# Three heads interleaved at the start of a projection, and the first attention loads issued inside it

### Which function is being tuned?

```python
def block(x, ctx_512, g_xattn, g_ffn, Wq, w_kc_q, w_kc_kv, W_qr, W_kr, Wo, w1, w2):
    n = layernorm(x)
    q_big = einsum('bshk,hkq->bshq', (n @ Wq.T).reshape(32, 112, 16, 128), w_kc_q)   # 384 per head
    q_r = einsum('bshq,hqr->bhsr', rope(q_big), W_qr)                               # 64 per head
    kv_r = rope(ctx_512)
    k_r = einsum('bld,hdr->bhlr', kv_r, W_kr)
    attn = softmax(einsum('bhsr,bhlr->bhsl', q_r, k_r))
    ctx_lat = einsum('bhsd,hkd->bhsk', einsum('bhsl,bld->bhsd', attn, kv_r), w_kc_kv)
    x = x + tanh(g_xattn) * (merge_heads(ctx_lat) @ Wo.T)
    return x + tanh(g_ffn) * bitlinear(gelu(bitlinear(layernorm(x), w1)), w2)   # int8 rows, ternary weights
```

### What was edited?

In `project`, the first stretch takes three heads in turn (`HR = 3`) for each of the eight groups: 24 units instead of 16. The four transposes of the next group lie in three units at the positions given by `row_use`, ScalarE normalises a block one unit before its transpose, and VectorE's measuring is split over two units. The first tables are loaded earlier, three heads' weights are split before the units, and the fourth head's at units 23 and 24.

The buffer that held x rows and feed-forward weights now lives on through attention. At unit 100 the key tables, the raw keys of sequence 0 and query chunks 0 to 2 are loaded into it, and at unit 110 GpSimd rotates these keys. `attend` starts with what is there. Its four output-weight loads are issued at chunks 1 to 4 and the feed-forward weights at chunks 12 to 16.

```diff
-    units = [(h, g) for g in range(NG) for h in range(2)] + [(h, g) for h in range(2, H) for g in range(NG)]
+    units = [(h, g) for g in range(NG) for h in range(HR)] + [(h, g) for h in range(HR, H) for g in range(NG)]
-    PAIRED = 2 * NG
+    PAIRED = HR * NG
+    wvo_units = [(PAIRED + 6 * h + 2) | 1 for h in range(H)]
+    def row_use(u, pos):
+        g, k = u // HR + 1, u % HR
+        if g >= NG:
+            return None
+        if k != 1:
+            return ("x", g, k // 2 * 3) if pos == 1 else None
+        places = (1, 2) if u % 2 == 0 else (0, 1)
+        return ("x", g, 1 + places.index(pos)) if pos in places else None
...
# sync, in project
+            if u == EARLY_LOAD:   # 100
+                sp.wait_ge(w_tern, 4 * JOBS)
+                sp.wait_ge(spare_filled, use_number("w", JOBS - 1, 1) + 1)
+                sp.wait_ge(stage_kept[0], 16 * JOBS)
+                cos_k, sin_k, raw, tmp, chunks = key_views(shared)
+                sp.dma_start(cos_k, t["cos_k"][:, :, :]).then_inc(early["tables_got"], 16)
+                sp.dma_start(sin_k, t["sin_k"][:, :, :]).then_inc(early["tables_got"], 16)
+                sp.dma_start(raw, key_rows(t, 0)).then_inc(early["kv_got"], 16)
+                for n in range(3):
+                    last = units.index((CH * n + CH - 1, 0)) // 2
+                    sp.wait_ge(kept[0], 16 * (last + 1))
+                    sp.wait_ge(kept[1], 16 * (last + 1))
+                    sp.dma_start(chunks[:, n, :, :], query_rows(t, n)).then_inc(early["q_got"][n], 16)
# gpsimd, in project
-        for h in range(2):
+        for h in range(HR):
             split_wq(h)
             split_kc(h)
-            if u == NG:
-                split_kc(2)
-            if u == NG + 2:
-                split_wq(2)
+            if u == PAIRED - 1:
+                split_wq(HR)
+            if u == PAIRED:
+                split_kc(HR)
+            if u == EARLY_TURN:   # 110
+                pool.wait_ge(early["tables_got"], 32)
+                key_sines(nc.gpsimd, early, 0)
+                key_cosines(nc.gpsimd, early, 0)
# scalar, in project
-            if u + 2 < PAIRED and u % 2 == 0:
-                normalise(u // 2 + 1, 0)
-                normalise(u // 2 + 1, 1)
             spare(u, 1)
...
+            for pos in range(3):
+                if u + 1 < PAIRED and row_use(u + 1, pos):
+                    normalise(*row_use(u + 1, pos)[1:])
# vector, in project
-            if u + 4 < PAIRED and u % 2 == 0:
-                for b in range(GB):
-                    measure(u // 2 + 2, b)
-            if u + 4 < PAIRED and u % 2 == 1:
-                aggregate(u // 2 + 2)
+            if u // HR + 2 < NG:
+                if u % HR < 2:
+                    measure(u // HR + 2, 2 * (u % HR))
+                    measure(u // HR + 2, 2 * (u % HR) + 1)
+                if u % HR == 1:
+                    aggregate(u // HR + 2)
+                if u % HR == 2:
+                    invert(u // HR + 2)
# sync, in attend
-        load_kv(0)
...
-        load_q(0)
-        load_q(1)
-        load_kv(1)
-        load_q(2)
         load_q(3)
         load_res(0)
         load_res(1)
-        sp.dma_start(w["w1T"][:, :, :], t["w1T"][:, :, :]).then_inc(w_got, 16)
...
+        load_kv(1)
         for n in range(NCH + 6):
...
+            if n == 12:
+                sp.dma_start(w["w1T"][:, :, :], t["w1T"][:, :, :]).then_inc(w_got, 16)
...
# gpsimd, in attend (key_sines and key_cosines are the same four operations as sines and cosines)
-        sines(0)
-        cosines(0)
-        for c in range(CPB):
-            pool.dma_start(w["Wvo"][:, c * CH:(c + 1) * CH, :, :], ...
-        kv_rest(0)
         q_rest(0)
+        kv_rest(0)
         for n in range(NCH):
+            if 1 <= n <= CPB:
+                c = n - 1
+                pool.dma_start(w["Wvo"][:, c * CH:(c + 1) * CH, :, :], ...
```

More of the change, by code:

```diff
@@ L39 @@
 JOBS, W2JOBS = 8, 4
+EARLY_LOAD, EARLY_TURN = 100, 110
 X_STEPS, W_STEPS = 8, 3
@@ L87, in program @@
         bank = ctx.enter_context(nc.psum_tensor("bank", [P, 8, BANK], F32))
+        early = {name: ctx.enter_context(nc.semaphore(name)) for name in ("tables_got", "kv_got", "kv_step")}
+        early["q_got"] = [ctx.enter_context(nc.semaphore(f"q_got{i}")) for i in range(QS)]
+        early["stay"] = sb("rows_then_weights_then_keys", [P, 2 * GB * DM])
         with ExitStack() as s:
-            project(nc, t, s, ident, gate_x, bank)
+            project(nc, t, early, s, ident, gate_x, bank)
         w = {
@@ L98, in program, with key_views, query_rows, key_rows @@
             w["Wvo"] = s.enter_context(nc.sbuf_tensor("Wvo", [P, H, 2, DM], F32R))
-            attend(nc, t, w, s, ident, gate_x, bank)
+            attend(nc, t, w, early, s, ident, gate_x, bank)
         with ExitStack() as s:
             ffn(nc, t, w, s, ident, bank)
-def project(nc, t, s, ident, gate_x, bank):
+def key_views(stay):
+    cos_k, sin_k, raw, tmp = (stay[0:LP, i * DQ:(i + 1) * DQ].rearrange("p (j d) -> p j d", j=LJ) for i in range(4))
+    chunks = stay[:, 4 * DQ:4 * DQ + QS * CW].rearrange("p (q u s) -> p q u s", q=QS, u=CH)
+    return cos_k, sin_k, raw, tmp, chunks
+def query_rows(t, n):
+    b, c = n // CPB, n % CPB
+    g, k = b // GB, b % GB
+    return t["absorbed"][g * H + c * CH:g * H + (c + 1) * CH, :, k * S:(k + 1) * S].rearrange("h p c -> p h c")
+def key_rows(t, b):
+    return t["ctx_512"][b].rearrange("(p j) d -> p j d", j=LJ)
+def key_sines(pool, early, b):
+    cos_k, sin_k, raw, tmp, _ = key_views(early["stay"])
+    half = DC // 2
+    pool.wait_ge(early["kv_got"], b * 16 + 16)
+    pool.tensor_tensor(tmp[:, :, 0:half], raw[:, :, half:DC], sin_k[:, :, 0:half], ALU.mult)
+    pool.tensor_tensor(tmp[:, :, half:DC], raw[:, :, 0:half], sin_k[:, :, half:DC], ALU.mult).then_inc(early["kv_step"], 1)
+def key_cosines(pool, early, b):
+    cos_k, sin_k, raw, tmp, _ = key_views(early["stay"])
+    pool.wait_ge(early["kv_step"], b * 3 + 1)
+    pool.tensor_tensor(raw, raw, cos_k, ALU.mult).then_inc(early["kv_step"], 1)
+    pool.wait_ge(early["kv_step"], b * 3 + 2)
+    pool.tensor_tensor(raw, raw, tmp, ALU.add).then_inc(early["kv_step"], 1)
+def project(nc, t, early, s, ident, gate_x, bank):
     def sb(name, shape, dt=F32):
@@ L133, in project @@
     ident_b = sb("ident_b", [P, P], BF16)
-    shared = sb("rows_then_weights", [P, 2 * GB * DM])
+    shared = early["stay"]
     rows = shared[0:S, :].rearrange("p (q b d) -> p q b d", q=2, b=GB)
@@ L150, in project @@
     wq_got, kc_got = sem("wq_got"), sem("kc_got")
-    r_got, wo_got, kv_got = sem("r_got"), sem("wo_got"), sem("kvw_got")
+    r_got, wo_got, kv_got = [sem(f"r_got{i}") for i in range(HR)], sem("wo_got"), sem("kvw_got")
     kc_high, kc_done, wq_high, wq_done, wvo_high, wvo_kept = (
@@ L164, in project @@
     block = s.enter_context(nc.Block())
-    units = [(h, g) for g in range(NG) for h in range(2)] + [(h, g) for h in range(2, H) for g in range(NG)]
+    units = [(h, g) for g in range(NG) for h in range(HR)] + [(h, g) for h in range(HR, H) for g in range(NG)]
     NU = len(units)
-    PAIRED = 2 * NG
+    PAIRED = HR * NG
+    wvo_units = [(PAIRED + 6 * h + 2) | 1 for h in range(H)]
     def last_unit(h):
-        return PAIRED - 2 + h if h < 2 else PAIRED + (h - 1) * NG - NG - 1
-    wvo_units = [(PAIRED + 7 * h) | 1 for h in range(H)]
+        return PAIRED - HR + h if h < HR else PAIRED + (h - HR + 1) * NG - 1
+    def row_use(u, pos):
[6 more added lines that the diff above has]
+        return ("x", g, 1 + places.index(pos)) if pos in places else None
     def spare_use(u, pos):
-        if u < PAIRED:
-            if u + 2 < PAIRED and (u % 2, pos) in ((0, 1), (0, 2), (1, 0), (1, 1)):
-                return "x", u // 2 + 1, ((0, 1), (0, 2), (1, 0), (1, 1)).index((u % 2, pos))
         if pos == 0 and u % 2 == 0 and 6 <= u <= NU + 4:
             return "e", u // 2 - 3, None
-        if u < PAIRED or u >= NU:
+        if u < PAIRED:
+            return row_use(u, pos)
+        if u >= NU:
             return None
@@ L187, in spare_use @@
             return "wvo", wvo_units.index(u), None
-        if pos == 2 and g in (5, 7) and h - 2 < JOBS:
-            return "w", h - 2, (g - 5) // 2
+        if pos == 2 and g in (5, 7) and h - HR < JOBS:
+            return "w", h - HR, (g - 5) // 2
         return None
@@ L238, in load_r @@
                 sp.wait_ge(spare_filled, use_number("e", last_unit(h - HR) // 2) + 1)
-            sp.dma_start(Wr[:, h % HR, :], t["Wr"][h]).then_inc(r_got, 16)
+            sp.dma_start(Wr[:, h % HR, :], t["Wr"][h]).then_inc(r_got[h % HR], 16)
         def load_wo(h):
@@ L316, in _ @@
             load_x(1, b)
+        sp.dma_start(cos_q[:, :, :], t["cos_q"][:, :, :]).then_inc(table_in, 16)
+        sp.dma_start(sin_q[:, :, :], t["sin_q"][:, :, :]).then_inc(table_in, 16)
+        sp.dma_start(gate_x[:, :], t["g_xattn"].rearrange("(a b) -> a b", a=1).to_broadcast((P, 1))).then_inc(table_in, 16)
```

(94 more changed lines are left out.)

### Where does the old version spend its time?

How to read it: one execution, slowest core, us unless ns; L and a number is a source line. 1 busy time by engine, 2 the same in 40 slices (tenths; PEclk the granted TensorE clock), 3 DMA queues, 4 the chain that set the end, 5 groups by cost and what they waited for, 6 DMA issues and landing times. The chain is left out here.

```text
span 2214.8 us, 34686 instructions
## 1 busy us (share of the span) xinstructions
PE 2085.3 (94%) x11091; PEld 1633.8 (74%) x11120; DVE 1580.3 (71%) x3435; ACT 1127.9 (51%) x2623; POOL 1682.6 (76%) x1400
## 2 busy tenths in 40 slices
PE   5779999999999999579999999999999999969998
PEld 4556677676767677369998899899998999945554
DVE  6778888777777777356666676666766676659886
ACT  3333233233222222256666666666666666649996
POOL 2337777777765565578889888898889888839998
PEclk8899999999999999789999999999999999989999
DMA  4112332333211211551111121212211112011221
GB/s 126 54 34 102 110 105 94 97 89 102 75 67 61 85 59 43 175 195 43 51 51 51 48 56 47 60 39 61 51 51 47 53 51 56 24 53 48 68 64 47
DMA packets 146181, 154.68 MB, mean 70 GB/s; under 512 B 85562, under 2 KB 116820, under 8 KB 145108
## 3 DMA queue, kind: packets, MB, share of 16 engines
q1 hardware_dynamic: 143892, 144.09, 21.5%
q0 software_dynamic: 2112, 8.39, 1.1%
HBM read 95.81 MB, written 56.63 MB: 69 GB/s over the span
## 5 line engine op out<-in xcount | busy, mean ns | idle before, releaser
L913 POOL TENSOR_SCALAR probs<-probs,r_sum 112x375 f32<-112x375 f32 x512 | 629.1, 1237 | 113.7 <-DVE r_sum L1097 113.5
L398 POOL TENSOR_TENSOR rope<-rope,rope_sin 128x448 f32<-128x448 f32 x384 | 449.0, 1184 | 338.5 <-DVE rope_sin L670 273.6
L1091 DVE TENSOR_REDUCE neg_max<-bank 112x1 f32<-112x375 f32 x512 | 278.2, 543 | 162.1 <-PE bank L961 160.1
L1050 ACT CAST pT<-bank 125x336 fp32r<-125x336 f32 x512 | 225.2, 440 | 238.6 <-PE bank L969 238.2
L1102 DVE TENSOR_TENSOR pT<-bank,pT 125x336 fp32r<-125x336 f32 x512 | 256.1, 500 | 100.8 <-ACT pT L1050 96.5
L1042 ACT ACTIVATE probs<-bank,neg_max 112x375 f32<-112x375 f32 x512 | 297.2, 581 | 45.1 <-DVE neg_max L1091 30.8
L667 DVE TENSOR_TENSOR rope<-bank,cos_q_sb 128x448 f32<-128x448 f32 x384 | 237.2, 618 | 66.0 <-PE bank L406 65.6
L969 PE MATMUL bank<-ident,probs 112*125 112x112 f32 x1536 | 248.0, 270 | 2.5 <-DVE pT L1102 1.5
L969 PEld LDWEIGHTS bank<-ident,probs 112*125 112x125 f32 x1536 | 241.9, 190 | 5.1 <-POOL probs L913 4.2
L542 ACT CAST q_high<-bank 128x448 fp32r<-128x448 f32 x128 | 68.0, 531 | 312.6 <-PE bank L406 312.6
L404 PE MATMUL bank<-xT,WqT 128*128 128x448 f32 x512 | 200.8, 392 | 14.7 <-DVE xT L613 10.4
(11 more groups left out here) (135 smaller groups left out, 4703.7 us busy)
## 6 DMA issues: line engine op xcount, KB each, us to landing
absorbed_scratch<-absorbed SPq DMA_DIRECT2D x128, 224.0 KB, 2.1
QC<-absorbed_scratch SPq DMA_DIRECT2D x128, 224.0 KB, 2.7
rows_then_weights<-in_L_ffn_w SPq DMA_DIRECT2D x8, 1024.0 KB, 5.5
wvo_scratch<-wvo_parts SPq DMA_DIRECT2D x16, 512.0 KB, 2.9
Wvo<-wvo_scratch POOLq DMA_DIRECT2D x4, 2048.0 KB, 18.1
rows_then_weights<-in_x SPq DMA_DIRECT2D x32, 224.0 KB, 2.6
x_rows<-in_x SPq DMA_DIRECT2D x28, 256.0 KB, 4.6
x_scratch<-x_rows SPq DMA_DIRECT2D x28, 256.0 KB, 2.1
```

The costliest lines, as they stand in the source:

```text
L398: nc.gpsimd.tensor_tensor(rope[:, v % RS, j, :], rope[:, v % RS, j, :], rope_sin[:, j, :], ALU.add).then_inc(summed, 1)
L913: nc.gpsimd.tensor_scalar(probs[:, m % PR, :], probs[:, m % PR, :], r_sum[:, 1, m % CH:m % CH + 1], None, ALU.mult).then_inc(scaled, 1)
L1050: nc.scalar.copy(pT[:, n % 2, 0, :, u, :], probs_out(m)).then_inc(p_high, 1)
L1091: nc.vector.tensor_reduce(neg_max[:, m % CH:m % CH + 1], score_in(m), AX.X, ALU.max, negate=True).then_inc(maxed, 1)
```

### How fast was the old version?

| what | value |
|---|---|
| time, median of 3 | 2211.32 us (2208.03 to 2216.3) |
| profiled execution | 2216.61 us, span 2214.8 us, mean granted TensorE clock 0.977 |
| TensorE (PE) busy | 2085.3 us, 94% |
| weight loads (PEld) | 1633.8 us, 74% |
| GpSimd (POOL) busy | 1682.6 us, 76% |
| VectorE (DVE) busy | 1580.3 us, 71% |
| ScalarE (ACT) busy | 1127.9 us, 51% |

### Faster or slower?

New time over old: 0.9761, so faster.

The kernel after takes 2160.34 us (median of 4, 2156.75 to 2161.54); the kernel before, beside it, 2212.99 us. The ratio is 0.9761, 95% interval 0.9738 to 0.9784: 52.65 us less. The two profiled executions took 2216.61 and 2160.73 us; that of before lies 3.6 us above its median, so up to that much of a difference between the two traces is not the change's.

A forecast was written before the change was run, and what follows sets the result against it. TensorE was held to be nearly full except in the projection's first stretch and the change of phase. 2211 - 18 - 21 + 3 = 2175 us, shaded to 2178 because VectorE may return part of the first term; range 2155 to 2198.

The forecast's parts named there:

- the two places: The projection's first stretch and the change of phase to attention, where TensorE is short of work: 18 and 21 us to gain.
- spreads the transposes: Projection's first stretch: four transposes over three units instead of two give each more matmul work to hide behind; no separate size.
- I expect half of the 35 us back: 18 us: Projection's first stretch, 55 to 200 us: of 35 us lost to gaps and a lower clock, 18 us come back.
- The first reason given for this step: First stretch, 55 to 180 us: normalising one unit ahead should remove the transposes' 8.7 us wait for ScalarE's normalisation.
- the two that it counted: Transposes' waits, 55 to 180 us: 8.7 us for ScalarE's normalisation, 9.3 us for VectorE to empty the spare bank.
- The warning that VectorE has little room: VectorE, already 81% busy in steady projection, has little room and may return part of the first stretch's 18 us.
- The predicted way to a slower time: VectorE delays transposes, three units take 35 us, the first stretch loses some 35 us; near 2226 us; chance of slower 0.03.
- The change of phase: From projection to attention: keys and three query chunks already on chip save about 13 and 8 us, together 21 us.
- the two waits that the prediction counted: TensorE's waits at attention's start: 14.7 us for first rotated keys, about 13 to go; 24.7 for query parts, about 8.
- The cost term: Key rotation inside the projection and the later split of the fourth head cost about 3 us.

### Why was the prediction right, and which of its terms was mis-sized?

**The direction and the two places were right.** The forecast was 2178 us (2155 to 2198); the kernel takes 2160.3 us against 2213.0, ratio 0.9761 (0.9738 to 0.9784). All of the gain lies in the projection's first stretch and at the start of attention, where TensorE had been short of work.

**The main cause is the first stretch, which gave twice the 18 us predicted.** The kernel after leads by 37.0 us at unit 24 (ScalarE's copy of that unit's projected query begins at 194.63 against 231.62 us). Two edits carry it. Of the first the prediction said that it spreads the transposes and so gives each more matmul work to hide behind; the added work counted, the spreading hardly. The second edit it did not see at all:

- *The third head.* With two heads again and all else as after, the kernel took 2179.3 us instead of 2160.3. A plain unit, one without preparation of x, takes 6.4 us; the preparation for a group of sequences cost 5.2 us over plain units with two heads and 2.6 us with three. It is the extra unit that counts, not the spreading of the transposes: with all four bunched in the first two of the three units the kernel took 2163.5 us, and the preparation 2.9 us a group. The waits fit this: with more work between two groups, the engines that pass a block on (TensorE, ScalarE, VectorE, then TensorE again) are more nearly done when the next group needs it. TensorE's idle time between 20 and 180 us, which holds the preparation of all seven groups past the first, fell from 29.8 us with two heads to 17.4 us with three and the transposes bunched, and to 13.2 us with them spread; its waits for the spare bank, through which every transpose passes, were 11.7, 4.4 and 1.9 us.
- *VectorE's order.* With nothing but this edit (two blocks measured in each unit, the scale worked out ahead of the rotation instead of behind it) the kernel before took 0.9948 of its time (0.9928 to 0.9969): 11.5 us less. A group of two units fell from 20.6 to 18.5 us, and between 20 and 180 us ScalarE's waits for the scale fell from 12.4 to 0.8 us and TensorE's for the normalisation behind it from 15.6 to 4.0 us.

In the traces VectorE's order alone brings unit 24 forward by 16.2 us, and three heads instead of two by another 20.3 us: together 36.5 of the 37.0.

**The step that failed was "I expect half of the 35 us back: 18 us".** The 35 us were what the prediction held to be lost between 55 and 200 us, at the steady stretch's 974 matmul records in 200 us, or 4.87 per us. The step was mis-sized in two ways. Preparation runs from the start, not from 55 us on: between 20 and 55 us TensorE got through 138 records instead of 100, some 8 us (114 and 124 records, 3 to 5 us, in two other kernels with the same first stretch). And between 55 and 200 us, 127 more records, or 26 us, came back rather than 18. That the total still fell inside the range is partly luck: this term was 19 us too small, and the forecast as a whole 17.7 us too long.

**The first reason given for this step was mostly wrong.** It was that normalising one unit ahead removes a wait of 8.7 us. With the normalisation put back into the unit of its transpose the kernel took 2164.3 us, 4 us more; with two heads it made no difference (2178.5 against 2179.3 us). In the kernel before, the normalisation itself waited 12.4 us for VectorE's scale between 20 and 180 us. Where the scale came earlier and the normalisation stayed in its old place, with two heads, that wait was 0.5 us, and an earlier place had little left to gain. The prediction also left out a third wait of about the same size as the two that it counted: from 55 to 180 us the Wq matmuls waited 7.7 us for the last transposed block of their group, and 3.8 us after.

**The warning that VectorE has little room was right as a fact and wrong as a limit.** VectorE is busy 135 of 160 us from 20 to 180 us after, 116 before. But of its 44 idle microseconds before, 37.0 were waits for ScalarE's copy of a transposed block; after, these waits are 19.2 us, and VectorE used the room for work. The predicted way to a slower time, three units taking 35 us, did not come: they take 21.8 us. (The 2226 us given for it should read 2225, or 2228 with the 3 us of cost.)

**Part of the gain is clock.** The stretch from 20 to 180 us shows it, before and then after:

```profile
20.00:180.00 160.00, 123.59 (x544) 91.01 (x543) 116.06 (x251) 55.32 (x99) 52.90 (x48) 0.87 0.19 59
```

```profile
20.00:180.00 160.00, 146.81 (x707) 109.06 (x707) 135.34 (x296) 59.29 (x110) 71.22 (x64) 0.96 0.20 62
```

In the steady stretch, 200 to 400 us before, a record takes 0.204 us of TensorE's busy time (199.03 us for 974), at a clock of 1.00, the upper of its two levels (1.2 and 2.4 GHz). From 20 to 180 us it took 123.59 / 544 = 0.227 us before, at a mean granted clock of 0.87, and 146.81 / 707 = 0.208 us after, at 0.96; these means lie between the two levels. One and the same matmul, the second of the three with Wq, took 407 ns on the mean before and 393 ns after, and 364 ns in the steady stretch. The clock was lower in the stretch with gaps and rose as they closed, so a gap cost more than its length: 544 x 0.023, some 12 us on top of the idle time before, an estimate, since the mix of matmuls is not quite the same. The clock of one and the same stretch also differs between executions: in three kernels that share this first stretch, that of after and two others, the mean granted from 20 to 55 us was 0.95, 0.85 and 0.80, with TensorE busy 28.4, 28.3 and 27.1 of the 35 us. The prediction had counted this in its rate of 4.87 records per us.

**The change of phase, from projection to attention, was sized well.** Predicted 21 us; the traces show 24.4 us between the last unit of the projection and the query copy of chunk 7, of which 14.0 us by the first score matmul. Of the two waits that the prediction counted, that of 14.7 us for the first rotated keys became 3.7 us for the new block to begin (11.0 us gone, 13 expected), and that of 24.7 us for query parts became 14.2 us (10.5 us gone, 8 expected). With keys and queries loaded only at the start of attention the kernel took 2171.6 us, 11.2 us more; with the bulk loads put back there 2165.9 us, 5.6 us more. The 24.4 us are more than these two together, 16.8 us, as far as one profile of each can tell; what the two do only jointly was not measured.

**The cost term was right in size, and half of its cause was wrong.** It put 3 us down to rotating keys inside the projection and to splitting the fourth head's weights later. The stretch from unit 24 to 127 did become 3.4 us longer, from 660.7 to 664.0 us, but it takes the same 664 us with the early key work left out. With two heads and the early key work it takes 661.3 us, so most of the 3.4 us comes with the third head. The reason was not tried: the later split may be part of it, and so may the first weight jobs and output-weight products, which lay before unit 24 when 16 units were interleaved and now lie behind it.

### What carries over to other kernels?

Where a stretch prepares operands in a chain over several engines, look for the operation at the head of the chain that stands behind unrelated work in its engine's program, and move that one: here a few short operations on VectorE, taken ahead of a rotation, gave 11.5 us (together with four measurements spread over two units, which were not tried apart from it), while moving the operation that was seen to wait gave 4 us or nothing. Then give each prepared block enough units of main work that the chain has caught up before the next block is due; at three units instead of two the preparation's cost fell to about half, whether its pieces were spread or bunched. Work in progress and lost clock are best counted in matmul records per microsecond, from the very start of the stretch.

### What did the runs show of the hardware that was not expected?

Short VectorE operations took up to six times as long beside a GpSimd operation, and which ones did depended on their inputs. The timeline of the kernel before, 106 to 109 us, with the scale worked out behind the rotation while GpSimd adds and splits:

```profile
106.11 1.14 POOL L398 TENSOR_TENSOR rope<-rope,rope_sin 128x448 f32<-128x448 f32 x1 [0.61 <-DVE rope_sin L673]
106.27 0.99 DVE L595 TENSOR_TENSOR x_small<-x_small 112x4 f32<-112x4 f32 x1
...
107.77 1.01 POOL L364 TENSOR_TENSOR Wkq<-kc_in,Wkq 128x384 fp32r<-128x384 f32 x1
107.95 0.18 DVE L603 RECIPROCAL x_small<-x_small 112x4 f32<-112x4 f32 x1
...
108.16 0.65 DVE L605 SCALAR_TENSOR_TENSOR x_small<-x_stat_sb,x_small 112x4 f32<-112x4 f32 x1
```

VectorE's operation of two tensors, four elements a partition, ends at 107.26 us, when GpSimd's ends (107.25), and the one at 108.16 us ends at 108.81, when the next of GpSimd does (108.78); the reciprocal in between, with one tensor, takes its 0.18 us while GpSimd works. With only VectorE's order changed in the kernel before, so that the same operation (line 595) comes while GpSimd is idle, it takes 0.163 us on the mean, against 0.883 us before. Its seven records from 20 to 180 us, before and then in that run:

```profile
L595 DVE TENSOR_TENSOR x_small<-x_small 112x4 f32<-112x4 f32 x7 | 6.2, 883 | 0.2
```

```profile
L595 DVE TENSOR_TENSOR x_small<-x_small 112x4 f32<-112x4 f32 x7 | 1.1, 163 | 0.2
```

The Trainium skill, "SBUF — State Buffer", section "SBUF: two separate sides", states that VectorE operations with two SBUF inputs and GpSimd operations that read SBUF take a shared pair of ports as an exclusive lock for the whole instruction; the trace agrees, with operations of 0.16 us stretched to 0.99 us. This lengthens the scale's chain by some 1 us a group before (the means of its three two-input operations add up to 1.46 us against 0.49 us in that run). The rest of the 2.1 us a group that VectorE's order gave may be the waiting behind the rotation; the two were not measured apart.
